# FFN weights dequantised by GpSimd and ScalarE alone: two exact 16-bit products per weight instead of a product, a cast and a subtraction

## The chip, the cores and the metric

The kernel runs on the eight cores of one Trainium2 chip. Each core takes half of the token tiles (128 tokens each) of one of the four sequences; all cores run the same program on the same weights. The metric is the device time of the slowest core in microseconds, as the median of several runs.

## The reference

The input x is [4, 1024, 512]. It is normalised per token, and the result xn feeds two branches:

```
xn = layernorm(x)
s  = attention(xn): 16 heads of 32, ALiBi bias, causal; then @ Wo + bo
w_gu, w_down = dequant(gate_up_packed, gate_up_scales), dequant(down_packed, down_scales)
gate, up = split(xn @ w_gu.T);  h = silu(gate) * up;  y = h @ w_down.T
g  = silu(y / rms(y))
out = x + s * g
```

`dequant` takes a four-bit code per weight, looks up one of sixteen values (0, 0.5, 1, 1.5, 2, 3, 4, 6 and their negatives) and multiplies it by a 16-bit float scale that 128 weights of one output row share. The FFN is 512 -> 2 x 1408 -> 512.

## The kernel before, in words

**Numbers.** Matmuls run on 16-bit floats, but every operand is kept as two of them, hi and lo, whose sum is the value. A product of two operands is three matmuls (hi*hi, hi*lo, lo*hi), written by `products` (line 677 of the profile).

**Stages.** A prologue (`PROLOGUE`, line 154) turns eight token tiles of xn, makes V for all heads and Q and K for the first four, and dequantises the first batch of FFN weights. Then comes a loop of 66 steps. In step s TensorE writes the scores of step s + 2, transposes the exponentials of step s - 1 (line 669), multiplies those of step s - 2 with V (line 764), and runs a piece or two of "filler" (line 677): gate, up and, later, Q and K of the next four heads and the down projection y. Four steps make a head, with scores 256, 1024, 512 and 768 wide; the first 256-wide scores of a head (line 744, bank `shorts`) are issued two steps ahead of its first step. `fill_plan` deals the filler out by cost: two pieces per step, one in some, and a piece is four matmuls of 512 columns. Counted from one head's first scores to the next's, the plan holds 7, 8, 8, 7, 8, 8, 7, 8, 8, 7 and 8 pieces, and then eight of which three belong to y and are shorter.

**The other engines in a step.** VectorE: the masked maximum of the next step's scores (line 1058, which writes the scores to SBUF too), the lo halves of the transposed exponentials (line 1009), the gate's and up's products (lines 1081, 1086), once a head a read of the output (`head_out`). ScalarE: the exponential (line 871), the hi halves (line 847), tanh of the gate (line 897), the hi half of h (line 913), Q and K with their biases (lines 859, 866). GpSimd: lo halves of Q, K (line 565) and h (line 602), the end of `head_out` (lines 590, 594). Every engine works through its own list in the order of the code; semaphores order them against each other. SP issues all DMAs from one queue, in order.

**FFN weights.** They are dequantised in 35 units of 128 rows by 512 columns (`dec`, numbered d; the four units of the batch with two tiles are 256 wide). Nine batches of three or four units share one decode: VectorE (`decode`, lines 1032 to 1045) shifts and masks the packed words into bytes that read as fp8 numbers, in two halves in two steps (`bits_at`). Then, per unit, in step `dec_at`:

1. GpSimd, `dec_scaled` (line 577), one step ahead: the fp8 numbers times the scales, to a 32-bit buffer `staged` (two of them).
2. ScalarE, `dec_to_hi` (line 881): the 16-bit hi half.
3. VectorE, `dec_to_lo` (line 1116): `staged` minus hi, the lo half.
4. SP, `turn_weights` (line 514): a transposing DMA of both halves to the matmul operand, one step later.

Units 0 to 3 are made in the prologue, units 4 to 15 in steps 2 to 5 and 8 to 15, 16 to 19 in steps 22 to 25, 20 to 23 (256 wide) in 29 to 32, 24 to 27 in 34 to 37, and the last seven in 39 to 42 and 44 to 46. There are four row buffers (`ROWS`), so unit d may be written once unit d - 4 is turned. The first gate pieces, in step 0, need units 0 to 3 turned (`weights_ready`). SP loads Q and K of each head, four DMAs each (`load_heads`, lines 489 and 496), which wait for the lo halves of Q and K from GpSimd.

```
DEC_SCALE = F_SCALE * 2.0 ** 14
dec_rows = [x_region[:, n * 512:(n + 1) * 512].bitcast(F16).rearrange("p (c n) -> p c n", c=2) for n in range(ROWS)]
LO_BY_DVE = [True for d in range(DECS)]
```

## Time and profile before

| | us |
|---|---|
| median of 3 runs (257.85 to 272.6) | 259.15 |
| the profiled execution | 257.43 |
| its span on the slowest core (253.1 to 255.6 over the eight) | 255.6 |
| PE busy in it | 239.0 (93%) |
| DVE busy | 207.5 (81%) |
| ACT busy | 166.6 (65%) |
| POOL busy | 108.2 (42%) |

PE is TensorE, DVE VectorE, ACT ScalarE, POOL GpSimd, SPq the DMA queue of SP. The busy shares are means over stages with different bounds, so the question in each stage is which engine the others wait for. An instruction's start is not held up by the end of the one before it on the same engine alone: in the order of time consecutive starts can lie closer than one duration.

### The profile page before, as it was taken

What the parts mean: (1) busy time and instruction counts of PE and PEld (TensorE: products, weight loads), DVE (VectorE), ACT (ScalarE), POOL (GpSimd) and SP (SyncE); (2) the same over time, 40 slices, a digit from 0 to 9 for tenths busy, and PEclk for the clock granted to TensorE, in tenths of its full rate; (3) what the DMA queues carried; (4) which work ended last, traced back from release to release, by engine and by line L of the source; (5) the groups of instructions that cost most, each with busy time, mean ns of one, the idle gap of its engine ahead of it and who ended that gap; (6) DMA issues with size and microseconds to landing.
All of it is one profiled execution on the core that took longest, in us unless ns stands there. A gap on an engine that the chain in (4) does not pass through costs nothing.

```text
span 255.6 us, 5247 instructions; the slowest of 8 cores (253.1 to 255.6 us)
## 1 busy us (share of the span) xinstructions
PE 239.0 (93%) x1813; PEld 138.6 (54%) x1813; DVE 207.5 (81%) x448; ACT 166.6 (65%) x295; POOL 108.2 (42%) x122
## 2 busy tenths in 40 slices
PE   6889999599897988999999999999999999999993
PEld 2344444255563554566575655655666666666541
DVE  4669966658999999978989999999898668777245
ACT  2533565358897677867866896878676578678220
POOL 2016786105537362343540774626540340306683
PEclk9999999889999999999999999999999999999998
DMA  6998334426363636332463313574889320310004
GB/s 173 271 303 227 104 60 98 102 60 94 90 76 83 122 90 128 84 113 64 90 99 71 73 39 75 117 149 105 88 111 186 110 53 13 99 65 4 1 3 164
DMA packets 49803, 25.93 MB, mean 101 GB/s; under 512 B 38128, under 2 KB 44400, under 8 KB 49648
## 3 DMA queue, kind: packets, MB, share of 16 engines
q1 hardware_dynamic: 49776, 25.59, 45.8%
q8 instruction: 15, 0.25, 0.4%
q14 instruction: 12, 0.10, 0.1%
HBM read 9.58 MB, written 1.05 MB: 42 GB/s over the span
## 4 chain that ended last, share of the span: by engine, by line
PE 68%; DVE 16%; issue 6%; DMA 4%; ACT 3%; SPq 1%; DVEq 0%; ACTq 0%
PE work L677 40%; PE pt L669 12%; PE ops L764 5%; DVE pt_sb L1009 4%; PE longs L744 3%; DVE x_region L1116 3%; DMA h_region<-in_wqkv 3%; DVE scores_sb L1058 3%; PE longs L778 2%; PE shorts L744 2%; DMA wgu_sb<-x_region 1%; PE work L778 1%; PE shorts L778 1%; DVE code_bits L1040 1%; ACT tf L859 1%
## 5 line engine op out<-in xcount | busy, mean ns | idle before, releaser
L847 ACT ACTIVATE pt_sb<-pt 128x512 f16<-128x512 f32 (+1 forms) x96 | 46.9, 523 | 32.6 <-PE pt L669 32.2
L677 PE MATMUL work<-xT,wgu_sb 128*128 128x512 f16 x264 | 64.1, 384 | 2.7 <-DMA wgu_sb<-x_region 2.7
L1009 DVE SCALAR_TENSOR_TENSOR pt_sb<-pt,pt_sb 128x512 f16<-128x512 f32 (+1 forms) x96 | 54.6, 596 | 14.4 <-ACT pt_sb L847 14.1
L871 ACT ACTIVATE scores_sb<-scores_sb,mn 128x256 f32<-128x256 f32 (+1 forms) x64 | 53.1, 829 | 11.8 <-DVE mn L1058 11.4
L577 POOL TENSOR_TENSOR x_region<-code_bits,scales_f 128x512 f32<-128x512 fp8e5 (+1 forms) x35 | 36.6, 1052 | 28.5 <-DVE x_region L1116 25.1
L669 PE MATMUL pt<-ident,scores_sb 128*128 128x128 f32 x320 | 46.1, 274 | 0.9 <-DVE pt_sb L1009 0.6
L669 PEld LDWEIGHTS pt<-ident,scores_sb 128*128 128x128 f32 x320 | 37.1, 141 | 12.9 <-issue 5.3
L677 PEld LDWEIGHTS work<-xT,wgu_sb 128*128 128x128 f16 x264 | 24.2, 98 | 26.8 <-DVE vals L1074 3.1
L677 PE MATMUL work<-xT,wqkv_sb 128*128 128x512 f16 x144 | 34.2, 379 | 0.6 <-issue 0.6
L1058 DVE CUSTOM_DVE_ANT_0 scores_sb<-longs,dist 128x1024 f32<-128x1024 f32 (+1 forms) x32 | 34.6, 1082 | 0.0
L677 PE MATMUL work<-wqkv_sb,h_region 128*128 128x512 f16 x132 | 31.4, 379 | 0.0
L602 POOL TENSOR_TENSOR h_region<-th,h_region 128x512 f16<-128x512 f32 x11 | 13.0, 1183 | 43.2 <-ACT h_region L913 43.2
L764 PEld LDWEIGHTS ops<-vals,pt_sb 128*128 128x128 f16 x640 | 27.9, 97 | 4.6
L764 PE MATMUL ops<-vals,pt_sb 128*128 128x66 f16 x640 | 29.8, 193 | 0.0
L1116 DVE TENSOR_TENSOR x_region<-x_region 128x512 f16<-128x512 f32 (+1 forms) x35 | 27.6, 790 | 1.9 <-ACT x_region L881 1.9
L565 POOL TENSOR_TENSOR qk_nat<-tf,qk_nat 128x512 f16<-128x512 f32 x12 | 14.8, 1231 | 16.8 <-ACT qk_nat L866 16.8
L881 ACT CAST x_region<-x_region 128x512 f16<-128x512 f32 (+1 forms) x35 | 20.8, 594 | 0.9 <-POOL x_region L577 0.8
L677 PEld LDWEIGHTS work<-xT,wqkv_sb 128*128 128x128 f16 x144 | 13.3, 98 | 14.3 <-issue 0.8
L677 PE MATMUL work<-wqkv_sb,xT 128*128 128x512 f16 x84 | 18.9, 379 | 1.1 <-DVE xT L1007 1.1
L1058 DVE CUSTOM_DVE_ANT_0 scores_sb<-shorts,dist 128x256 f32<-128x256 f32 (+1 forms) x32 | 17.6, 548 | 2.9 <-PE shorts L744 2.9
L677 PEld LDWEIGHTS work<-wqkv_sb,h_region 128*128 128x128 f16 x132 | 12.0, 98 | 11.6
L744 PE MATMUL longs<-k,q 128*128 128x512 f16 x64 | 17.7, 359 | 0.3 <-DVE mn L1058 0.2
(79 smaller groups left out, 274.6 us busy)
## 6 DMA issues: line engine op xcount, KB each, us to landing
k<-qk_nat SPq DMA_DIRECT2D x64, 64.0 KB, 2.0
h_region<-in_wqkv SPq DMA_DIRECT2D x12, 256.0 KB, 8.4
q<-qk_nat SPq DMA_DIRECT2D x64, 32.0 KB, 1.8
x_region<-in_x SPq DMA_DIRECT2D x3, 512.0 KB, 9.4
x_region<-in_wo SPq DMA_DIRECT2D x1, 1024.0 KB, 7.4
x_region<-in_x SPq DMA_DIRECT2D x1, 1024.0 KB, 6.8
out<-x_region SPq DMA_DIRECT2D x4, 256.0 KB, 2.1
code_region<-in_gu_packed SPq DMA_DIRECT2D x1, 704.0 KB, 7.9
```

What stands on the lines that cost most here:

```text
L565: nc.gpsimd.tensor_tensor(qk_nat[:, buf, 1, cols], tf[:, i % 2, :], qk_nat[:, buf, 0, cols], ALU.subtract).then_inc(qk_lo, 1)
L577: nc.gpsimd.tensor_tensor(staged[:, d % 2, 0:dec_width(d)].rearrange("p (t n) -> p t n", n=P), made, scales, ALU.mult).then_inc(dec_made, 1)
L669: mm = nc.tensor.transpose(pt[u % 2][:, i * P:(i + 1) * P], source(i), ident[:, :])
L677: mm = nc.tensor.matmul(dst, *terms[i], start=(i == 0), stop=(i == n - 1))
L744: mm = nc.tensor.matmul(slots[s % 2][:, c:e], q4[:, h % 2, i * P:(i + 1) * P], k4[:, h % 2, c:e], start=True, stop=True)
L764: mm = nc.tensor.matmul(dst, pt_sb[:, place, c, b * P:(b + 1) * P], vals[:, t, h, :], start=(t == 0 and c == 0), stop=(t == 2 * i + 1 and ...
L847: nc.scalar.activation(dst, src, ACT.Copy, scale=scale).then_inc(unit_hi, 1)
L871: nc.scalar.activation(scores_of[n], scores_of[n], ACT.Exp, bias=mn[:, s % 4:s % 4 + 1], scale=-1.0).then_inc(exp_done, 1)
L881: nc.scalar.copy(dec_rows_of(d, 0), staged[:, d % 2, 0:dec_width(d)]).then_inc(dec_hi, 1)
L1009: nc.vector.scalar_tensor_tensor(out=dst, in0=src, scalar=scale, in1=hi, op0=ALU.mult, op1=ALU.subtract).then_inc(unit_lo, 1)
L1058: nc.vector.tensor_tensor_reduce(scores_of[n], slots[s % 2][:, 0:WIDTH[n]], dist[:, S - WIDTH[n]:S], -SLOPES[s // QT] / QK_SCALE ** 2, 3e3 ...
L1116: nc.vector.tensor_tensor(dec_rows_of(d, 1), staged[:, d % 2, 0:dec_width(d)], dec_rows_of(d, 0), ALU.subtract).then_inc(dec_lo[1], 1)
```

## The change

The scale is cut to a shorter 16-bit float whose last two bits are zero (VectorE, `cut_scales`, an AND on the bits), and the rest of it is kept as a second scale; GpSimd turns both to 32 bits. A four-bit value times the cut scale fits 16 bits without rounding, and so does its product with the rest. So hi is value times cut scale and lo is value times rest, and nothing has to be subtracted. Even units are made by GpSimd in one product of 2 x 512 outputs, odd ones by ScalarE in eight activations of 128 columns (four blocks for hi and four for lo) whose scale is read from memory. VectorE no longer takes part, and the buffer `staged` is gone. In the prologue the four units stand closer together and SP turns all four ahead of the first head's loads.

```diff
     PROLOGUE = [("x", 0), ("x", 1), ("v", 0), ("v", 1), ("x", 2), ("x", 3), ("v", 2), ("v", 3), ("x", 4), ("x", 5),
-                ("qk", 0), ("x", 6), ("x", 7), ("dec", 0), ("v", 4), ("dec", 1), ("qk", 1), ("dec", 2), ("qk", 2),
-                ("v", 5), ("dec", 3), ("v", 6), ("v", 7)]
+                ("qk", 0), ("x", 6), ("x", 7), ("dec", 0), ("dec", 1), ("v", 4), ("dec", 2), ("dec", 3), ("qk", 1),
+                ("qk", 2), ("v", 5), ("v", 6), ("v", 7)]
...
-    LO_BY_DVE = [True for d in range(DECS)]
+    MAKER = ['act' if d % 2 else 'pool' for d in range(DECS)]
...
+        def dec_free(engine, d):
+            engine.wait_ge(codes, batch_of[d] + 1)
+            engine.wait_ge(scales_done, 1)
+            if d >= ROWS:
+                engine.wait_ge(dec_turned[d % ROWS], turned_count(d - ROWS))
+            else:
+                engine.wait_ge(unit_full, unit["x", 3] + 1)
...
-            turn_weights(0)
-            turn_weights(1)
+            for d in range(first_dec[1]):
+                turn_weights(d)
             load_heads(0)
-            turn_weights(2)
-            turn_weights(3)
             load_heads(1)
...
-            def dec_scaled(d):
...
+            def make_dec(d):
+                dec_free(pool, d)
+                no = dec_width(d) // P
+                nc.gpsimd.tensor_tensor(
+                    dec_rows[d % ROWS][:, :, 0:dec_width(d)].rearrange("p c (t n) -> p c t n", n=P),
+                    dec_codes(d).unsqueeze(1).broadcast_to([P, 2, no, P]),
+                    dec_scales(d).unsqueeze(3).broadcast_to([P, 2, no, P]), ALU.mult).then_inc(dec_made["pool"], 1)
...
-            nc.gpsimd.tensor_scalar(scales_f32[:, :], scales_in[:, :], DEC_SCALE, None, ALU.mult).then_inc(scales_done, 1)
-            dec_scaled(0)
-            dec_scaled(1)
-            qk_to_lo(0)
-            dec_scaled(2)
-            qk_to_lo(1)
-            dec_scaled(3)
-            qk_to_lo(2)
+            pool.wait_ge(scales_short, 1)
+            nc.gpsimd.tensor_scalar(scales_f32[:, 0, :], scales_cut[:, :], DEC_SCALE, None,
+                                    ALU.mult).then_inc(scales_short, 1)
+            nc.gpsimd.tensor_tensor(scales_f32[:, 1, :], scales_in[:, :], scales_cut[:, :],
+                                    ALU.subtract).then_inc(scales_short, 1)
+            pool.wait_ge(scales_short, 3)
+            nc.gpsimd.tensor_scalar(scales_f32[:, 1, :], scales_f32[:, 1, :], DEC_SCALE, None,
+                                    ALU.mult).then_inc(scales_done, 1)
+            for d in range(first_dec[1]):
+                if MAKER[d] == "pool":
+                    make_dec(d)
+            for i in range(3):
+                qk_to_lo(i)
...
-            def dec_to_hi(d):
...
+            def make_dec(d):
+                dec_free(act, d)
+                for c in range(2):
+                    for n in range(dec_width(d) // P):
+                        mm = nc.scalar.activation(dec_rows_of(d, c)[:, n * P:(n + 1) * P], dec_codes(d)[:, n, :],
+                                                  ACT.Copy, scale=dec_scales(d)[:, c, n:n + 1])
+                mm.then_inc(dec_made["act"], 1)
...
                 if k >= 2:
-                    dve.wait_ge(dec_made, first_dec[k - 1])
+                    for maker in sorted(set(MAKER)):
+                        if maker in MAKER[:first_dec[k - 1]]:
+                            dve.wait_ge(dec_made[maker], MAKER[:first_dec[k - 1]].count(maker))
...
-            def dec_to_lo(d):
...
+            def cut_scales():
+                dve.wait_ge(scales_loaded, 32)
+                nc.vector.tensor_scalar(scales_cut[:, :].bitcast(U32), scales_in[:, :].bitcast(U32), 0xFFFCFFFC, None,
+                                        ALU.bitwise_and).then_inc(scales_short, 1)
```

ScalarE's list in the prologue, before, from the first QK piece (`tf`, `qk_nat`) on; `vals` is V's hi half, `x_region` a unit's hi half, `wqkv_sb` a weight's hi half:

```order
L859 ACTIVATE tf<-work,colb,col 128x512
L866 CAST qk_nat<-tf 128x512
L847 ACTIVATE xT<-pt 128x4x128 x2
L881 CAST x_region<-x_region 128x512
L892 ACTIVATE vals<-work 128x16x32
L881 CAST x_region<-x_region 128x512
L859 ACTIVATE tf<-work,colb,col 128x512
L866 CAST qk_nat<-tf 128x512
L881 CAST x_region<-x_region 128x512
```

The same place with the change (line numbers are those of the changed file):

```order
L862 ACTIVATE tf<-work,colb,col 128x512
L869 CAST qk_nat<-tf 128x512
L850 ACTIVATE xT<-pt 128x4x128 x2
L881 ACTIVATE x_region<-code_bits,scales_f 128x128 x8
L894 ACTIVATE vals<-work 128x16x32
L881 ACTIVATE x_region<-code_bits,scales_f 128x128 x8
L862 ACTIVATE tf<-work,colb,col 128x512
L869 CAST qk_nat<-tf 128x512
```

Units 1 and 3 now stand ahead of the second QK piece, sixteen instructions where two casts were.

SP's queue at the end of the prologue, before (`wgu_sb` is the turned weights, `q` and `k` a head's loads):

```order
L514 DMA_TRANSPOSE wgu_sb<-x_region 128x8x128 x2
L489 DMA q<-qk_nat 32x512 x4
L496 DMA k<-qk_nat 32x1024 x4
L514 DMA_TRANSPOSE wgu_sb<-x_region 128x8x128 x2
L489 DMA q<-qk_nat 32x512 x4
```

The same place with the change:

```order
L527 DMA_TRANSPOSE wgu_sb<-x_region 128x8x128 x4
L502 DMA q<-qk_nat 32x512 x4
L509 DMA k<-qk_nat 32x1024 x4
L502 DMA q<-qk_nat 32x512 x4
L509 DMA k<-qk_nat 32x1024 x4
```

The transposes of units 2 and 3 moved ahead of the first head's loads.

ScalarE's list in steps 3 to 5 of the loop, before (units 5 and 6):

```order
L871 ACTIVATE scores_sb<-scores_sb,mn 128x768
L847 ACTIVATE pt_sb<-pt 128x512
L859 ACTIVATE tf<-work,colb,col 128x512
L866 CAST qk_nat<-tf 128x512
L881 CAST x_region<-x_region 128x512
L871 ACTIVATE scores_sb<-scores_sb,mn 128x256
L847 ACTIVATE pt_sb<-pt 128x512
L847 ACTIVATE pt_sb<-pt 128x256
L881 CAST x_region<-x_region 128x512
L871 ACTIVATE scores_sb<-scores_sb,mn 128x1024
```

The same place with the change:

```order
L874 ACTIVATE scores_sb<-scores_sb,mn 128x768
L850 ACTIVATE pt_sb<-pt 128x512
L862 ACTIVATE tf<-work,colb,col 128x512
L869 CAST qk_nat<-tf 128x512
L881 ACTIVATE x_region<-code_bits,scales_f 128x128 x8
L874 ACTIVATE scores_sb<-scores_sb,mn 128x256
L850 ACTIVATE pt_sb<-pt 128x512
L850 ACTIVATE pt_sb<-pt 128x256
L874 ACTIVATE scores_sb<-scores_sb,mn 128x1024
```

An odd unit's eight instructions stand between one step's QK reads and the next step's exponential; an even unit leaves ScalarE's list altogether.

## Rows read from the trace of the kernel before

**Rows 1.** Busy time cut at heads: stretch, its length, then PE, PEld, DVE, ACT, POOL.
```profile
54.44:66.59 12.15, 10.94 (x95) 6.58 (x94) 10.16 (x24) 10.38 (x19) 3.61 (x4) 1.00 0.47 82
66.59:79.75 13.16, 11.58 (x99) 7.11 (x99) 12.62 (x28) 10.83 (x21) 7.04 (x8) 1.00 0.49 76
79.75:92.91 13.16, 12.20 (x99) 7.03 (x99) 13.13 (x28) 9.60 (x18) 6.45 (x8) 1.00 0.57 109
92.91:105.22 12.31, 11.39 (x94) 6.47 (x95) 12.21 (x27) 9.43 (x17) 5.23 (x6) 1.00 0.57 117
...
116.66:128.03 11.37, 11.37 (x100) 7.17 (x99) 10.32 (x21) 8.77 (x16) 5.49 (x6) 1.00 0.39 83
128.03:138.54 10.51, 10.51 (x96) 6.77 (x94) 9.59 (x25) 7.44 (x14) 3.13 (x5) 1.00 0.52 89
...
150.09:162.51 12.42, 12.01 (x99) 7.01 (x98) 12.32 (x30) 9.90 (x18) 6.25 (x8) 1.00 0.44 92
...
173.51:185.10 11.59, 11.59 (x99) 7.10 (x100) 10.90 (x25) 8.37 (x15) 6.58 (x8) 1.00 0.72 103
```

**Rows 2.** Order of time, PE, loop's start: start, duration, line, operation, [idle before].
```profile
45.16 0.27 PE L744 MATMUL shorts<-k,q 128*128 128x256 f16 x1
...
48.54 3.02 PE L677 MATMUL work<-xT,wgu_sb 128*128 128x512 f16 x8 [2.68 <-DMA wgu_sb<-x_region]
...
55.42 1.89 PE L677 MATMUL work<-xT,wqkv_sb 128*128 128x512 f16 x8
```

**Rows 3.** Busy time of 48 to 56 us; after POOL's the granted clock.
```profile
48.00:56.00 8.00, 7.46 (x33) 3.92 (x34) 3.29 (x8) 3.46 (x6) 0.00 (x0) 0.79 0.24 61
```

**Rows 4.** Groups of instructions: line, operation, count | busy, mean ns | idle before.
```profile
L577 POOL TENSOR_TENSOR x_region<-code_bits,scales_f 128x512 f32<-128x512 fp8e5 x31 | 33.9, 1097 | 28.5 <-DVE x_region L1116 25.1 <-DVE code_bits L1045 3.4
L1116 DVE TENSOR_TENSOR x_region<-x_region 128x512 f16<-128x512 f32 x31 | 24.8, 800 | 1.4 <-ACT x_region L881 1.4
L881 ACT CAST x_region<-x_region 128x512 f16<-128x512 f32 x31 | 19.2, 619 | 0.8 <-POOL x_region L577 0.8
L577 POOL TENSOR_TENSOR x_region<-code_bits,scales_f 128x256 f32<-128x256 fp8e5 x4 | 2.8, 706 | 0.0
```

**Rows 5.** Order of time, POOL, the scales before the first unit.
```profile
28.00 0.84 POOL L628 TENSOR_SCALAR scales_f<-scales_in 128x132 f32<-128x132 f16 x1
```

**Rows 6.** Order of time, ACT, four instructions in a row from 147 us.
```profile
147.11 0.62 ACT L866 CAST qk_nat<-tf 128x512 f16<-128x512 f32 x1
147.63 0.40 ACT L881 CAST x_region<-x_region 128x256 f16<-128x256 f32 x1
147.94 1.15 ACT L871 ACTIVATE scores_sb<-scores_sb,mn 128x1024 f32<-128x1024 f32 x1
148.99 0.36 ACT L847 ACTIVATE pt_sb<-pt 128x256 f16<-128x256 f32 x1
```

**Rows 7.** Order of time, DVE: end of the first decode, first maximum.
```profile
30.14 0.43 DVE L1045 TENSOR_SCALAR code_bits<-code_bits 128x512 uint32<-128x512 uint32 x1
...
47.55 0.41 DVE L1058 CUSTOM_DVE_ANT_0 scores_sb<-shorts,dist 128x256 f32<-128x256 f32 x1
```

**Rows 8.** Order of time, ACT, before the loop: last X halves, second QK piece.
```profile
30.29 1.08 ACT L847 ACTIVATE xT<-pt 128x512 f16<-128x512 f32 x2
...
35.00 0.78 ACT L859 ACTIVATE tf<-work,colb,col 128x512 f32<-128x512 f32 x1 [1.49 <-PE work L677]
```

**Rows 9.** SP's queue, K of the first head; and the page's DMA issues (to landing).
```profile
40.47 2.49 SPq L496 DMA_DIRECT2D k<-qk_nat  x4
...
k<-qk_nat SPq DMA_DIRECT2D x64, 64.0 KB, 2.0
```

**Rows 10.** Order of time at 77 us: a POOL operation and the DVE one beside it.
```profile
77.26 1.19 POOL L602 TENSOR_TENSOR h_region<-th,h_region 128x512 f16<-128x512 f32 x1 [2.49 <-ACT h_region L913]
...
77.35 1.65 DVE L1116 TENSOR_TENSOR x_region<-x_region 128x512 f16<-128x512 f32 x1
```

More of the change, by code:

```diff
@@ L424, in dec_rows_of, with made, dec_codes @@
             return dec_rows[d % ROWS][:, c, 0:dec_width(d)]
-        def lo_made(d):
-            return dec_lo[LO_BY_DVE[d]], sum(LO_BY_DVE[e] == LO_BY_DVE[d] for e in range(d + 1))
+        def made(d):
+            return dec_made[MAKER[d]], MAKER[:d + 1].count(MAKER[d])
         def turned_count(d):
             return 16 * sum(1 + (dec_width(e) < 4 * P) for e in range(d % ROWS, d + 1, ROWS))
-        def dec_blocks(d):
+        def dec_codes(d):
             k = batch_of[d]
@@ L438, in dec_blocks, with dec_scales @@
             _, _, no, ng = batches[k]
-            made = code_bits[:, k % 2, 0:no * ng, :, :].bitcast(F8).rearrange("p (t g) q b -> p g t (q b)", g=ng)[:, g, :, 0:256:2]
+            return code_bits[:, k % 2, 0:no * ng, :, :].bitcast(F8).rearrange(
+                "p (t g) q b -> p g t (q b)", g=ng)[:, g, :, 0:256:2]
+        def dec_scales(d):
+            k = batch_of[d]
             at = scale_at[k]
-            scales = scales_f32[:, at:at + no * ng].rearrange("p (t g) -> p g t", g=ng)[:, g, :]
-            return made, scales.unsqueeze(2).broadcast_to([P, no, P])
+            _, _, no, ng = batches[k]
+            return scales_f32[:, :, at:at + no * ng].rearrange("p c (t g) -> p g c t", g=ng)[:, d - first_dec[k], :, :]
+        def dec_free(engine, d):
[5 more added lines that the diff above has]
+                engine.wait_ge(unit_full, unit["x", 3] + 1)
         block = ctx.enter_context(nc.Block())
@@ L638, in _ @@
             for s in range(LAST + 1):
-                if s - 1 in dec_at and not LO_BY_DVE[dec_at[s - 1]]:
-                    dec_to_lo(dec_at[s - 1])
-                if s + 1 in dec_at:
-                    dec_scaled(dec_at[s + 1])
                 for kind, i in ENDED[s]:
@@ L649, in _ @@
                     nc.gpsimd.tensor_scalar(bo_sb, bo_sb, V_SCALE * W_SCALE, None, ALU.mult).then_inc(bias_done, 1)
+                if s in dec_at and MAKER[dec_at[s]] == "pool":
+                    make_dec(dec_at[s])
                 if s in (LAST - 3, LAST - 2):
@@ L961, in _ @@
                     out_to_hi(OUT_STEP[s])
-                if s in dec_at:
-                    dec_to_hi(dec_at[s])
+                if s in dec_at and MAKER[dec_at[s]] == "act":
+                    make_dec(dec_at[s])
                 if s == LAST:
@@ L1193, in _ @@
                     out_to_lo(OUT_STEP[s])
-                if s in dec_at and LO_BY_DVE[dec_at[s]]:
-                    dec_to_lo(dec_at[s])
                 if s == LAST:
```

43 lines of the change are left out of this document (8 added, 35 removed).

## The prediction

> **What bounds the kernel now.** The first view to read is the table of busy time cut at the heads of the loop. TensorE issues the first 256-wide scores of a head every four steps, and the stretch from one of them to the next is one head. In [rows 1] the columns to compare are the length of the stretch and the busy times of PE, DVE and ACT. The heads at 116.66 and 128.03 us show PE busy from end to end: 11.37 us is what TensorE needs for a head with eight pieces of filler work, and 10.51 us for one with seven. The plan of fillers gives 7, 8, 8 and 7 pieces to the four heads from 54.44 to 105.22 us, so TensorE alone would need 10.51 + 11.37 + 11.37 + 10.51 = 43.8 us there. They take 50.8. In three of these four heads DVE is busy 12.62 of 13.16, 13.13 of 13.16 and 12.21 of 12.31 us, so VectorE sets the pace. The head at 150.09 us is alike (12.32 of 12.42). Elsewhere PE is the bound. So VectorE work that goes is worth something in four or five of the twelve heads, at most 7.0 us in the first four and about 1.0 at 150, and nothing in the others.
>
> The second view is the order of time at the start of the loop. TensorE's first matmuls on FFN weights start at 48.54 us after 2.68 us of waiting for the transposed weights, and eight of them take 3.02 us, where eight of the same shape take 1.89 us seven microseconds later [rows 2]. The granted clock of 48 to 56 us is 0.79, where the stretches around it have 1.00 [rows 3]. So a late weight costs TensorE 2.7 us of waiting and about 1.1 us at the lower of its two levels (1.2 instead of 2.4 GHz).
>
> **The change, part by part.** One unit is a 512-column row of weights. Before, it costs GpSimd a product of 1.097 us, ScalarE a cast of 0.619 us and VectorE a subtraction of 0.800 us [rows 4]. There are 35 units, 31 of them full: 4 come before the loop, 31 in it.
>
> VectorE loses all 35 subtractions. In the first four heads it loses three, two, four and three (12 x 0.8 = 9.6 us with their stalls), which leaves it about 8 to 10.5 us per head. That is under TensorE's 10.51 to 11.37, so VectorE stops being the bound.
>
> GpSimd makes 18 units in one product of 1024 outputs. From 256 to 512 outputs its product grows from 0.706 to 1.097 us [rows 4], so 1024 should take 1.9 us (2.2 if it were just twice the row). 18 x 1.9 is 34 us against 33.9 + 2.8 = 36.7 before: no difference, and GpSimd is busy 7 us of 13 at most [rows 1]. Its two more small operations on the scales stand before the first unit (0.84 us for the one there now [rows 5]) and cost about 1.4 us there, counted below.
>
> ScalarE is the term that decides. It loses 35 casts and makes 17 units in eight 128-wide blocks each, 128 instructions in all since two units are half as wide. No row shows a 128-wide product with a scale read from memory. What a row in a queue costs is the distance between starts. In [rows 6] a 512-wide cast takes 0.52 us until the next start (147.11 to 147.63) and a 256-wide one 0.31, so an element costs 0.82 ns and an instruction without an operand 0.10 us. The exponential, which reads a bias from memory as the new product reads its scale, takes 1.05 us for 1024 (147.94 to 148.99), so 0.21 us and the elements. From below, a block is 0.10 + 0.105 = 0.205 us and a unit 1.6 us. From above, a block hides nothing of its own duration: the exponential's 1.15 us less 0.84 for its elements is 0.31, with the 128 elements 0.415, and the unit 3.3 us. I take the exponential's distance, 0.315 us per block and **2.5 us per unit**, since that row has the same kind of operand.
>
> The rows show starts overlapping: the 256-wide cast lasts 0.40 us and the next instruction starts after 0.31 [rows 6]. Against the change speaks the Trainium skill, page "VectorE: DVE Perf Modes", section "The TRN2 errata — SBUF-src ops pay a fixed extra latency per instruction": the latency is exposed between instructions, so many small tiles each pay it, and tiles of 512 and more are advised. Taken at its word it gives the full duration per block, the slower rival below; the overlap in this trace says part of it is hidden.
>
> So the first four heads become, by ScalarE's busy time less 0.52 per cast plus 2.5 per odd unit: 10.38 - 2.1 + 5.0 = 13.3, 10.83 - 1.0 + 2.5 = 12.3, 9.60 - 2.1 + 5.0 = 12.5, 9.43 - 1.0 + 2.5 = 10.9. The sum is 49.0 against 50.8. **ScalarE becomes the bound** in three heads that VectorE bound before. In front of them ScalarE idles (3.46 us busy of 8 [rows 3]), which gives back some 0.7; the rest of its run-ahead, about a step, is what keeps single bursts of 2.5 us from reaching TensorE. Value: -2.0 us of a possible -7.0. Later: the heads at 116.66 and 150.09 get 8.77 - 2.1 + 5.0 = 11.7 against 11.37, and 9.90 - 2.1 + 5.0 = 12.8 against 12.42, that at 173.51 8.37 - 1.6 + 5.0 = 11.8 against 11.59. These three lose some 0.3 each; the remaining heads have two, one or no odd unit and gain what VectorE gives back (about 0.9 together). Sum of the later part: 0.
>
> Start of the loop. The codes are ready at 30.6 us [rows 7], now some 0.2 later behind the cut of the scales; ScalarE is free at 31.4 [rows 8] and the scales are ready at about the same time. GpSimd makes units 0 and 2 from 31.2 to 35.1, ScalarE unit 1 from 31.4 to 33.9, then a V read, then unit 3 to 36.9. All four transposes stand before any head's loads in SP's queue, so they are issued by 38.2, and the weights are there before 42: the wait of 2.68 us goes. Late instead is the read of the second QK piece, which stands behind unit 3 on ScalarE: 36.9 instead of 35.00 [rows 8]. GpSimd's residues of it end at 39.4, and SP issues the first head's four Q loads from then (2.5 us), then its four K loads (2.49 us, before at 40.47) to 44.4, and K lands 2.0 us later [rows 9]: at 46.4 us instead of before TensorE asks at 45.16 [rows 2]. So scores start 1.2 us late, and the first gate pieces at 47.1 instead of 48.54. That is -1.4. TensorE's gap shrinks to 1.2 us; if its clock then stays at its higher level, another -1.1. VectorE's first maximum (47.55 [rows 7]) is ready in time, having four subtractions less ahead. Value: -2.5, between 0 (unit of 3.3 us: everything behind unit 3 slips 1.6 more) and -3.6 (unit of 1.6: no gap at all).
>
> New waits: VectorE's decode of batch k now waits for both makers of batch k-2, of which ScalarE's last comes earlier in VectorE's own order than the read it has already waited for; no cost. On ScalarE and GpSimd a unit waits until the row's buffer is turned, as the cast did; behind it on ScalarE stands the next exponential, and TensorE's transposes wait for that. The cast of before never idled for it, so none is priced.
>
> The sum is -2.5 - 2.0 + 0 = **-4.5 us**. The profiled execution took 257.43 us (span 255.6), so 252.9; the median of the runs shown is 1.7 above it, 259.15, and the same difference gives **254.6**, 1.7% less.
>
> **The rivals.** (A) Every block pays its whole duration: 3.3 us per odd unit. Then ScalarE needs 14.9, 13.1, 14.1 and 11.7 in the first four heads (53.8 against 50.8, +3.0), and 13.3, 14.4 and 13.4 in the three later ones (+5.7); less some 2 of run-ahead and with no gain at the start that is +6.7, **266 us, slower**. It decides from 3.2 us per unit. For it: blocks of 128, each with an operand from memory. Against it: all distances in [rows 6] are shorter than the durations. (B) ScalarE reads the scale for nothing: 1.6 us. Then its four heads are 11.5, 11.4, 10.7 and 10.0, with TensorE's own need where that is longer 44.8 (-6.0), the later heads -1.5 and the start -3.6: **248 us**. (C) VectorE is held by GpSimd's longer products. In [rows 10] a subtraction with both inputs in SBUF lasts 1.65 us, where its mean is 0.80, beside a GpSimd operation that began just before. A product of 1.9 us can hold the decode operations twice as long as one of 1.1. If each of the 14 halves of a decode in the loop is held 0.8 us more and ScalarE, near its limit, can't make up for a third of it, 4 of the 4.5 us go: **258.6 us**. Against it: the 35 subtractions, the most frequent victims, are gone.
>
> **How the numbers follow.** Forecast 0.57, A 0.11, B 0.13, C 0.19. A measurement of this kernel can tell about 2% from no change, so faster means under 253.97. The forecast, with some 2 us of spread around 254.6, has a third of its chance (0.20) below that; with B faster is 0.33. Slower is A, 0.11. Within 2% is the rest, 0.56. The range leaves out half of A and half of B: 249.5 to 261; the forecast's own is 251.5 to 258.
>
> **What would show it.** Distances of 0.3 us between starts of ScalarE's blocks and 2.5 us per odd unit; GpSimd's products near 1.9 us; no wait for weights before the first gate pieces and a gap of about 1 us before the first scores; in the first four heads ScalarE busy nearly throughout and VectorE at 8 to 10.5 us, stretches of about 12.6, 12.3, 12.5 and 11; ScalarE's busy time up by some 25 us (17 x 2.5 less 35 x 0.5). Wrong would be: blocks at 0.2 or 0.4 us, the first four heads shorter than 46 us or longer than 52, or a clock below 1.00 where the loop starts.

## The result, and the profile after

The changed kernel takes **260.64 us** (median of 9 runs, 258.54 to 275.12), the kernel before 258.73 in the same comparison. The ratio is 1.0095 with a 95% interval of 1.0063 to 1.0126: 0.95% slower, where 1.7% faster was forecast. Times here and below are medians of all executions, while the ratios leave out those, like the one of 275.12 us, in which the cores of a die showed a lower granted clock. The profiled execution took 260.69 us with a span of 258.9 on core 3; the span before was 255.6, on core 2.

**By heads.** The first view is the busy time of each engine from one head's first scores to the next's, on core 3 of the changed kernel: the first four heads, then the ninth to the eleventh. Heads are counted as in the prediction: the first is the stretch that begins at 54.44 us before and at 50.32 now. (The loop's very first scores come at 45.24, which is why some expectations call the scores at 50.32 those of the second head.) The columns are the stretch, its length, the busy times with instruction counts, TensorE's granted clock, the DMA share and GB/s.

```profile
core 3: us, PE busy (x) PEld busy (x) DVE busy (x) ACT busy (x) POOL busy (x), PEclk, DMA share, GB/s
50.32:62.30 11.98, 10.88 (x96) 6.67 (x94) 8.16 (x21) 10.34 (x22) 3.04 (x2) 1.00 0.37 82
62.30:75.07 12.77, 11.77 (x99) 7.03 (x99) 10.30 (x26) 12.44 (x30) 4.18 (x5) 1.00 0.34 72
75.07:89.20 14.13, 12.11 (x98) 7.13 (x99) 13.86 (x24) 13.56 (x36) 8.34 (x7) 1.00 0.72 109
89.20:101.19 11.99, 10.88 (x94) 6.70 (x95) 11.24 (x24) 10.98 (x23) 5.22 (x5) 1.00 0.57 116
...
146.68:158.14 11.46, 11.46 (x99) 7.09 (x98) 10.61 (x28) 10.07 (x22) 4.86 (x5) 1.00 0.25 60
158.14:176.43 18.29, 13.43 (x96) 7.99 (x95) 8.45 (x22) 10.98 (x28) 4.91 (x5) 0.81 0.56 99
176.43:188.33 11.90, 11.81 (x100) 7.18 (x98) 9.62 (x23) 11.19 (x28) 7.07 (x7) 1.00 0.48 101
```

Against [rows 1] three things stand out. The first head begins at 50.32 us and no longer at 54.44. The first four heads take 50.87 us together, as before (50.78). And the tenth head takes 18.29 us instead of 11.00, at a granted clock of 0.81. From the slowest core before (core 2) to the slowest now (core 3), 4.1 us are gained at the start, 0.1 lost in the first four heads and 7.3 in the tenth, and the rest cancels: +3.3 us, the difference of the spans.

**The start.** The order of time on TensorE, to be held against [rows 2]:

```profile
45.24 0.28 PE L747 MATMUL shorts<-k,q 128*128 128x256 f16 x1
...
45.80 1.89 PE L680 MATMUL work<-xT,wgu_sb 128*128 128x512 f16 x8
...
50.32 0.27 PE L747 MATMUL shorts<-k,q 128*128 128x256 f16 x1
```

The scores are not late. The first eight matmuls on FFN weights follow at once, with no wait, and take 1.89 us instead of 3.02. Over the eight cores the first head begins 3.1 us earlier on average (50.33 against 53.42).

**The units.** Two groups, which answer to [rows 4] (count, busy time in us and mean duration in ns, idle time ahead and what ended it):

```profile
L881 ACT ACTIVATE x_region<-code_bits,scales_f 128x128 f16<-128x128 fp8e5 x128 | 39.2, 393 | 3.9 <-DMA wgu_sb<-x_region 3.9
L580 POOL TENSOR_TENSOR x_region<-code_bits,scales_f 128x1024 f16<-128x1024 fp8e5 (+1 forms) x18 | 33.4, 1859 | 2.0 <-DVE code_bits L1050 1.2
```

The last column of the first row has what ScalarE's casts of units had not in [rows 4]: 3.9 us of idle time that the transposing DMA of a unit ended.

**The tenth head.** ScalarE's order of time on core 3:

```profile
151.61 2.44 ACT L881 ACTIVATE x_region<-code_bits,scales_f 128x128 f16<-128x128 fp8e5 x8
153.96 0.49 ACT L874 ACTIVATE scores_sb<-scores_sb,mn 128x256 f32<-128x256 f32 x1
...
156.61 0.62 ACT L915 CAST h_region<-th 128x512 f16<-128x512 f32 x1
161.16 2.44 ACT L881 ACTIVATE x_region<-code_bits,scales_f 128x128 f16<-128x128 fp8e5 x8 [3.92 <-DMA wgu_sb<-x_region]
163.50 0.71 ACT L874 ACTIVATE scores_sb<-scores_sb,mn 128x512 f32<-128x512 f32 x1
```

and TensorE's:

```profile
160.11 0.59 PE L747 MATMUL longs<-k,q 128*128 128x512 f16 x2
165.56 1.09 PE L672 MATMUL pt<-ident,scores_sb 128*128 128x128 f32 x4 [4.86 <-DVE pt_sb L1012]
...
167.34 3.60 PE L680 MATMUL work<-xT,wgu_sb 128*128 128x512 f16 x8
```

The eight activations at 161.16 are unit 27. They wait 3.92 us until unit 23, which used the same row buffer, has been turned. Behind them stands the next exponential, and TensorE's transposes need it: TensorE idles 4.86 us, and its granted clock falls:

```profile
core 3: us, PE busy (x) PEld busy (x) DVE busy (x) ACT busy (x) POOL busy (x), PEclk, DMA share, GB/s
...
152.00:160.00 8.00, 8.00 (x65) 4.95 (x64) 6.59 (x16) 5.16 (x14) 2.72 (x3) 1.00 0.51 80
160.00:168.00 8.00, 3.14 (x29) 2.24 (x28) 3.24 (x9) 6.20 (x15) 3.05 (x4) 0.77 0.46 100
168.00:176.00 8.00, 8.00 (x53) 4.19 (x52) 4.53 (x11) 4.35 (x12) 0.00 (x0) 0.80 0.53 101
```

Eight filler matmuls of 1.89 us take 3.60. In the whole tenth head TensorE is busy for 13.43 us; where nothing waits for a buffer (core 3 of e1 below) it is busy for 10.70 of 11.54 us. So of the 6.75 us between the two, 4.0 are more idle time and 2.7 longer busy time at the lower clock. The unit's wait is 0.5 to 3.9 us over the eight cores, and the tenth head takes 12.2 to 18.3 us accordingly; every other head agrees between cores to some hundredths.

**Why the buffer is late.** SP's queue on the same core:

```profile
135.12 2.43 SPq L509 DMA_DIRECT2D k<-qk_nat  x4
140.72 9.72 SPq L523 DMA_TRANSPOSE wgu_sb<-x_region  x6
150.49 2.42 SPq L502 DMA_DIRECT2D q<-qk_nat  x4
152.95 2.43 SPq L509 DMA_DIRECT2D k<-qk_nat  x4
155.43 2.48 SPq L523 DMA_TRANSPOSE wgu_sb<-x_region  x2
```

Units 20 to 23 are 256 wide and take two transposes each. The six of units 20 to 22, a head's eight loads and the two of unit 23 follow each other from 140.72 to 157.9, with no more than 1.2 us of waiting among them. But SP was done with the loads before at 137.55 and stood idle for 3.2 us: unit 20 wasn't made. GpSimd's order of time shows why:

```profile
129.02 0.46 POOL L594 TENSOR_TENSOR xo<-xo,bv_sb 128x128 f32<-128x128 f32 x1
137.29 1.16 POOL L602 TENSOR_TENSOR h_region<-th,h_region 128x512 f16<-128x512 f32 x1 [7.82 <-ACT h_region L915]
138.40 0.46 POOL L590 TENSOR_TENSOR xo<-ored,rsum 128x128 f32<-128x128 f32 x1
138.94 0.52 POOL L594 TENSOR_TENSOR xo<-xo,bv_sb 128x128 f32<-128x128 f32 x1
139.42 1.22 POOL L580 TENSOR_TENSOR x_region<-code_bits,scales_f 128x512 f16<-128x512 fp8e5 x1
```

GpSimd idles 7.82 us until ScalarE has made the hi half (line 915) whose residue (line 602, up piece 5) stands next, and only then makes unit 20. In the kernel before, `dec_scaled` stood a step earlier in GpSimd's list and ahead of the step's residues; the new `make_dec` stands in the unit's own step and behind them. On core 2 of the kernel before, GpSimd made units 20 and 21 ahead of that wait, and SP's chain followed its loads at once (138.89 and 2.49 make 141.38), 8.6 us ahead of the ninth head at 150.09 us:

```profile
132.51 1.19 POOL L577 TENSOR_TENSOR x_region<-code_bits,scales_f 128x256 f32<-128x256 fp8e5 x2
141.01 1.16 POOL L602 TENSOR_TENSOR h_region<-th,h_region 128x512 f16<-128x512 f32 x1 [7.30 <-ACT h_region L913]
```

```profile
138.89 2.49 SPq L496 DMA_DIRECT2D k<-qk_nat  x4
141.47 9.09 SPq L510 DMA_TRANSPOSE wgu_sb<-x_region  x6
```

Whether unit 20's place is the cause, and not only what stands beside it, two experiments on this head tell (e8 and e13).

### The profile page after: what moved, and what is told of

Its sections match the earlier page's. It is cut to its first block, busy times and chain, and to the rows that moved or that the text cites. A ratio compares the mean times of both kernels' runs of the same rounds, so it can differ in the third digit from the quotient of the medians.

```text
span 258.9 us, 5259 instructions; the slowest of 8 cores (252.6 to 258.9 us)
## 1 busy us (share of the span) xinstructions
PE 239.1 (92%) x1813; PEld 139.7 (54%) x1813; DVE 187.1 (72%) x414; ACT 183.7 (71%) x388; POOL 103.4 (40%) x107
## 4 chain that ended last, share of the span: by engine, by line
PE 65%; ACT 10%; DVE 8%; SPq 5%; DMA 5%; issue 5%; ACTq 0%; DVEq 0%
PE work L680 39%; PE pt L672 12%; PE ops L767 5%; ACT x_region L881 4%; PE longs L747 3%; DMA h_region<-in_wqkv 3%; SPq L523 2%; PE longs L781 2%; ACT pt_sb L850 2%; DMA wgu_sb<-x_region 2%; ACT scores_sb L874 2%; DVE pt_sb L1012 2%; DVE scores_sb L1063 2%; PE shorts L747 1%; ACT tf L862 1%
## 5 line engine op out<-in xcount | busy, mean ns | idle before, releaser
L672 PEld LDWEIGHTS pt<-ident,scores_sb 128*128 128x128 f32 x320 | 37.5, 142 | 19.2 <-issue 10.9
L881 ACT ACTIVATE x_region<-code_bits,scales_f 128x128 f16<-128x128 fp8e5 x128 | 39.2, 393 | 3.9 <-DMA wgu_sb<-x_region 3.9
L580 POOL TENSOR_TENSOR x_region<-code_bits,scales_f 128x1024 f16<-128x1024 fp8e5 (+1 forms) x18 | 33.4, 1859 | 2.0 <-DVE code_bits L1050 1.2
L574 POOL TENSOR_TENSOR qk_nat<-tf,qk_nat 128x512 f16<-128x512 f32 x12 | 14.2, 1184 | 32.5 <-ACT qk_nat L869 32.5
L680 PEld LDWEIGHTS work<-xT,wqkv_sb 128*128 128x128 f16 x144 | 13.3, 98 | 14.5 <-issue 0.8
L680 PEld LDWEIGHTS work<-wqkv_sb,h_region 128*128 128x128 f16 x132 | 12.0, 97 | 11.6
L590 POOL TENSOR_TENSOR xo<-ored,rsum 128x128 f32<-128x128 f32 x16 | 7.2, 450 | 23.2 <-DVE ored L1072 23.1
```

The source lines that it names most:

```text
L574: nc.gpsimd.tensor_tensor(qk_nat[:, buf, 1, cols], tf[:, i % 2, :], qk_nat[:, buf, 0, cols], ALU.subtract).then_inc(qk_lo, 1)
L580: nc.gpsimd.tensor_tensor(dec_rows[d % ROWS][:, :, 0:dec_width(d)].rearrange("p c (t n) -> p c t n", n=P), dec_codes(d).unsqueeze(1).broad ...
L672: mm = nc.tensor.transpose(pt[u % 2][:, i * P:(i + 1) * P], source(i), ident[:, :])
L680: mm = nc.tensor.matmul(dst, *terms[i], start=(i == 0), stop=(i == n - 1))
L881: mm = nc.scalar.activation(dec_rows_of(d, c)[:, n * P:(n + 1) * P], dec_codes(d)[:, n, :], ACT.Copy, scale=dec_scales(d)[:, c, n:n + 1])
```

## The experiments

Theory 1, the first one held: the loop has moved ahead by 4 us, SP hasn't, so unit 27 meets an unturned buffer. Theory 2: ScalarE simply has too much to do. Theory 3, that unit 20 stands in the wrong place of GpSimd's list, was formed only when theory 1 had fallen. The table has the lengths in us of the heads that differ, worked out from the starts of TensorE's 256-wide scores (over the cores where they disagree).

| kernel | head 1 | 2 | 3 | 4 | 9 | 10 | 11 | time | ratio to before (95%) |
|---|---|---|---|---|---|---|---|---|---|
| before | 12.2 | 13.2 | 13.2 | 12.3 | 12.4 | 11.0 | 11.6 | 257.4 to 258.7 | 1 |
| changed | 12.0 | 12.8 | 14.1 | 12.0 | 11.5 | 12.2 to 18.3 | 11.9 | 260.64 | 1.0095 (1.0063 to 1.0126) |
| e1_rows6 | 12.0 | 12.8 | 14.1 | 12.0 | 11.5 | 11.5 | 11.9 | 255.38 | 0.9896 (0.9859 to 0.9934) |
| e2_swap6 | 12.0 | 12.8 | 14.1 | 12.0 | 13.1 | 10.5 to 11.7 | 11.9 to 13.4 | 257.66 | 0.9988 (0.9957 to 1.0018) |
| e3_before_neworder | 12.2 | 13.2 | 13.2 | 12.3 | 12.4 | 11.0 | 11.6 | 255.69 | 0.9903 (0.9871 to 0.9935) |
| e4_oldorder | 12.0 | 12.8 | 14.1 | 12.0 | 11.5 | 11.9 to 15.9 | 11.9 | 264.83 | 1.0212 (1.0137 to 1.0286) |
| e5_rows6_split | 12.0 | 12.8 | 13.5 | 11.1 | 11.5 | 11.8 | 11.9 | 253.32 | 0.9827 (0.9767 to 0.9888) |
| e6_rows6_pool4_15 | 12.4 | 11.6 | 16.0 | 12.8 to 13.4 | 11.5 | 11.5 | 11.9 | 256.62 | 0.9955 (0.9927 to 0.9982) |
| e7_rows6_act4_15 | 13.4 | 14.9 to 16.6 | 16.2 | 16.6 | 11.5 | 11.5 | 11.9 | 266.11 | one run |
| e8_ahead | 12.0 | 12.8 | 14.1 to 14.5 | 11.0 | 11.5 | 11.5 to 12.0 | 11.5 to 11.9 | 254.83 | 0.9879 (0.9811 to 0.9946) |
| e10_ahead_split | 12.0 | 12.8 | 12.6 to 13.4 | 11.0 to 11.4 | 11.5 | 11.5 to 12.5 | 11.4 to 11.9 | 253.77 | 0.9836 (0.9810 to 0.9863) |
| e11_ahead_split_pool7 | 12.0 | 11.7 | 12.6 to 13.3 | 11.0 to 11.3 | 11.5 | 11.5 to 12.5 | 11.4 to 11.9 | 252.69 | 0.9804 (0.9777 to 0.9830) |
| e12_ahead_oldorder | 12.0 | 12.8 | 12.6 to 14.2 | 11.0 to 12.0 | 11.5 | 11.7 to 13.9 | 11.4 to 11.8 | 258.04 | 0.9998 (0.9964 to 1.0032) |
| e13_unit20 | 12.0 | 12.8 | 14.1 | 12.0 | 11.5 | 11.5 | 11.9 | 254.81 | 0.9886 (0.9851 to 0.9922) |

**Six row buffers.**

```diff
-ROWS = 4
+ROWS = 6
-                engine.wait_ge(unit_full, unit["x", 3] + 1)
+                engine.wait_ge(unit_full, unit["x", max(d, 3)] + 1)
+                        for d in range(DECS - ROWS, DECS):
+                            sp.wait_ge(dec_turned[d % ROWS], turned_count(d))
                         sp.dma_start(wo_in, wo).then_inc(wo_loaded, 16)
```

> The changed kernel with six row buffers instead of four, so that unit 27 uses the buffer of unit 21 and not that of unit 23. Theory 1 (ScalarE's unit 27 stands waiting for a buffer whose transposes SP issues late, with the next exponentials behind it): ScalarE's idle time ahead of unit 27 goes (3.92 us on the profiled core), the tenth head of the loop takes 11 to 12.5 us on every core instead of 12.2 to 18.3, and the slowest core comes to where core 5 of the changed kernel already is, which waited 0.5 us: a span of about 252.5, 253 to 255 us in all, 0.98 of the kernel before. Theory 2 (ScalarE's total work has become too much, the wait is only where it shows): tenth head and time stay, 260 us.

The wait is gone on every core, and with it about 5 us (ratio 0.990 instead of 1.010). ScalarE on core 3:

```profile
157.27 0.62 ACT L917 CAST h_region<-th 128x512 f16<-128x512 f32 x1
157.80 2.44 ACT L883 ACTIVATE x_region<-code_bits,scales_f 128x128 f16<-128x128 fp8e5 x8
160.15 0.71 ACT L876 ACTIVATE scores_sb<-scores_sb,mn 128x512 f32<-128x512 f32 x1
```

ScalarE has as much to do as in the changed kernel, so theory 2 falls for this head, which takes 11.54 us on every core. That the wait for the buffer is the loss is shown; why the buffer is late is not.

**The wait put on GpSimd.**

```diff
-    MAKER = ['act' if d % 2 else 'pool' for d in range(DECS)]
+    MAKER = ['act' if d % 2 != (24 <= d < 28) else 'pool' for d in range(DECS)]
```

> The changed kernel with four row buffers, but in the batch of units 24 to 27 GpSimd makes 25 and 27 and ScalarE 24 and 26; as many blocks on ScalarE. Theory 1: the wait for the turned buffer, some 4 us ahead of unit 27, now stands on GpSimd, where nothing that TensorE needs soon is queued behind it; ScalarE doesn't idle there, the tenth head takes 11 to 12.5 us and the time is that of six buffers within 1 us (253 to 255). Theory 2 (ScalarE's amount of work): 260 us. A third outcome, that GpSimd's wait holds a residue that is needed: tenth or eleventh head still 13 us or more, 256 to 259.

The wait for a buffer no longer lengthens the tenth head, but the ninth takes 13.1 us instead of 11.5. On ScalarE it now holds units 24 and 26, sixteen blocks, where it held unit 25 alone: one unit more costs 1.6 us there. On core 0 the tenth head is 10.5 us and the eleventh 13.4. So theory 1 gets its tenth head and not its time (257.66, where 253 to 255 were expected), and the amount of ScalarE's work does count, in another head than theory 2 had it.

**Old order ahead of the loop.**

```diff
-            for d in range(first_dec[1]):
-                turn_weights(d)
+            turn_weights(0)
+            turn_weights(1)
             load_heads(0)
+            turn_weights(2)
+            turn_weights(3)
             load_heads(1)
```

(and `PROLOGUE` and GpSimd's first residues as before)

> The changed kernel with the order of before ahead of the loop (SP's transposes 2 and 3 behind the first head's loads, the V read and QK pieces between the units): the units are still made by GpSimd and ScalarE. Theory 1: the first scores of the second head come 2.5 to 4 us later than in the changed kernel (53 to 54.5 instead of 50.3), ScalarE reaches unit 27 that much later and waits 0 to 1.5 us for it, the tenth head takes 11.5 to 13 us, and the time is 256 to 259 us: what the start had gained is what the wait took. Theory 2 (the wait has its own cause in the units' length): start lost and tenth head still 16 to 18 us, 263 to 265 us.

Theory 1 in this form falls. The start's gain is lost (the first head begins at 51.7 to 54.2 us), and the tenth head still takes up to 15.9: SP's chain comes later by as much as the loop, and on core 1, for instance, it again begins 6.0 us ahead of the ninth head (142.14 and 148.12). The time is in the range of this expectation's theory 2, which had only said that the wait has a cause in the units themselves.

**New order in the kernel before.** The same edit the other way round, with the units made in three operations and VectorE's four subtractions placed ahead of and behind the V read of token tile 4.

> The kernel before with only the order ahead of the loop changed (SP issues transposes 0 to 3 ahead of the first heads' loads, the four units are made one behind the other). The units are made as before, in three operations. Theory 1: part of the gain at the start is there (first scores of the second head at 51 to 53 instead of 54.4), SP's narrow transposes come no earlier than in the kernel before, and ScalarE's cast of unit 27, which did not idle before, now waits 1 to 3 us; the time is 256 to 260 us, no gain or a small one. Rival (the wait needs the new making of units): no wait ahead of the cast of unit 27, 254 to 256 us.

The first head begins at 49.7 to 51.5 us, 2.7 us earlier on average, nearly all of the start's gain of 3.1, and the tenth stays at 11.00: no wait, 0.990. Theory 1 had expected a wait here and is gone; the rival in its expectation held. The gain at the start belongs to the order, the wait to the new making of units. What the new making also changes is unit 20's place in GpSimd's list: theory 3.

**Products a step ahead in GpSimd's list.**

```diff
             for s in range(LAST + 1):
+                if s + 1 in dec_at and MAKER[dec_at[s + 1]] == "pool":
+                    make_dec(dec_at[s + 1])
                 for kind, i in ENDED[s]:
                     item(kind, i)
...
-                if s in dec_at and MAKER[dec_at[s]] == "pool":
-                    make_dec(dec_at[s])
```

> The changed kernel, four row buffers, start order kept; only the place of GpSimd's product in its queue is changed: a step earlier, ahead of the residues of that step, where the product of the kernel before stood. Theory 3 (unit 20's product stands behind the residue of the FFN's up piece 5, so SP's chain of narrow transposes begins 3 us late against the loop, stays late, and unit 27's buffer is not turned in time): SP's six narrow transposes begin at about 137.5 instead of 140.7 us, unit 27 does not idle, the tenth head takes 11 to 12 us, 255 to 256 us in all as with six buffers. Theory 1 in its first form (the loop has moved ahead of an SP that can't follow): SP no earlier, tenth head 12 to 18 us, 260 us.

254.83 us with four row buffers: theory 3 holds. The fourth head falls by 1.0 us as well, which theory 3 had not foreseen. There a decode operation of VectorE stood beside one of GpSimd's products in the changed kernel, and no longer does; the first row is the changed kernel's, the second that of e8, both on core 3:

```profile
94.01 2.02 DVE L1050 TENSOR_SCALAR code_bits<-code_bits 128x512 uint32<-128x512 uint32 x1
```

```profile
93.34 0.43 DVE L1050 TENSOR_SCALAR code_bits<-code_bits 128x512 uint32<-128x512 uint32 x1
```

**Unit 20 alone a step ahead.** The edit of e8, for d = 20 only.

> The changed kernel, four row buffers, with one instruction moved: GpSimd makes unit 20 a step earlier, ahead of the residue of up piece 5; every other product keeps its place. Theory 3 (the lateness of this one unit delays SP's whole chain of narrow transposes): SP's chain begins some 8.7 us before the ninth head instead of 6.0, unit 27 no longer idles by more than 0.5 us, the tenth head takes 11.5 to 12 us, the fourth stays at 12.0, time 255 to 256 us. If the gain of moving all products came from elsewhere (VectorE, the other units): tenth head 12 to 18 us and 259 to 261.

One moved instruction gives 254.81 us, a ratio of 0.989 instead of 1.010, with 11.5 us in the tenth head on all eight cores. GpSimd on core 3:

```profile
129.79 1.05 POOL L580 TENSOR_TENSOR x_region<-code_bits,scales_f 128x512 f16<-128x512 fp8e5 x1
137.66 1.16 POOL L602 TENSOR_TENSOR h_region<-th,h_region 128x512 f16<-128x512 f32 x1 [6.81 <-ACT h_region L917]
```

and SP:

```profile
135.48 2.43 SPq L509 DMA_DIRECT2D k<-qk_nat  x4
138.01 8.12 SPq L523 DMA_TRANSPOSE wgu_sb<-x_region  x6
...
151.11 2.48 SPq L523 DMA_TRANSPOSE wgu_sb<-x_region  x2
```

SP's chain follows its loads without a gap and begins 9.0 us ahead of the ninth head (which starts at 147.06), where it began 6.0 us ahead in the changed kernel (140.72 and 146.68). That settles the cause of the wait in the tenth head.

**Shorter products on GpSimd** (on six buffers).

```diff
-                nc.gpsimd.tensor_tensor(
-                    dec_rows[d % ROWS][:, :, 0:dec_width(d)].rearrange("p c (t n) -> p c t n", n=P),
-                    dec_codes(d).unsqueeze(1).broadcast_to([P, 2, no, P]),
-                    dec_scales(d).unsqueeze(3).broadcast_to([P, 2, no, P]), ALU.mult).then_inc(dec_made["pool"], 1)
+                for c in range(2):
+                    mm = nc.gpsimd.tensor_tensor(
+                        dec_rows_of(d, c).rearrange("p (t n) -> p t n", n=P), dec_codes(d),
+                        dec_scales(d)[:, c, :].unsqueeze(2).broadcast_to([P, no, P]), ALU.mult)
+                mm.then_inc(dec_made["pool"], 1)
```

> Six row buffers, and each product of 1024 outputs on GpSimd is issued as two of 512 (scale and rest one after the other); same values, two instructions of about 1.1 us for one of 1.9. Theory H (VectorE is held by GpSimd's long products in the first four heads, 50.9 us with six buffers): VectorE's held operations last at most 1.3 us instead of 2.0 to 2.2, the third head falls from 14.1 to about 13, the four heads to 49.5 to 50, time 254 to 254.5. Theory A (ScalarE's load sets these heads): no head changes by more than 0.2 us, 255.4. Against both: two products occupy GpSimd longer (2.2 for 1.9), VectorE loses the same time in more pieces, nothing changes or 0.5 us is lost.

Against six buffers alone the third head falls by 0.64, the fourth by 0.87, the four together to 49.4, and the time by about 2 to 253.32. The hold on VectorE (an instruction that lasts longer than its like because a GpSimd operation runs beside it) is real, but the gain in the third head is about half of what was expected. In the changed kernel VectorE's order of time has, in the third head,

```profile
75.57 2.17 DVE L1001 SCALAR_TENSOR_TENSOR wqkv_sb<-h_region,wqkv_sb 128x512 f16<-128x512 f32 x1
...
80.34 0.68 DVE L1001 SCALAR_TENSOR_TENSOR wqkv_sb<-h_region,wqkv_sb 128x512 f16<-128x512 f32 x1
...
85.99 2.00 DVE L1038 TENSOR_SCALAR code_bits<-code_region 128x256 uint32<-128x256 uint32 x1
```

beside two products on GpSimd that began just ahead of the held instructions:

```profile
75.29 1.91 POOL L580 TENSOR_TENSOR x_region<-code_bits,scales_f 128x1024 f16<-128x1024 fp8e5 x1
...
85.88 1.96 POOL L580 TENSOR_TENSOR x_region<-code_bits,scales_f 128x1024 f16<-128x1024 fp8e5 x1
```

With the products cut in two, the instructions that took 2.17 and 2.00 us take 1.31 and 1.13 (core 5), but the one that took 0.68 now takes 1.50: part of the hold only moves.

**GpSimd or ScalarE alone in the first four heads** (on six buffers).

```diff
-    MAKER = ['act' if d % 2 else 'pool' for d in range(DECS)]
+    MAKER = ['act' if d % 2 and not 4 <= d < 16 else 'pool' for d in range(DECS)]
```

> Six row buffers, and GpSimd makes all of units 4 to 15, those of the first four heads; ScalarE loses six units of 2.4 us there (48 blocks). Theory A (ScalarE's load sets the first four heads): they take 11 to 11.7 us each, 45 us instead of 50.9, and the time is 250 us. Theory H (VectorE held by GpSimd): six more products hold VectorE; VectorE stays busy nearly throughout and the four heads take 50 to 53 us, 255 to 257. Both halves true: some 48 to 49 us, 253.

> Six row buffers, and ScalarE makes all of units 4 to 15; GpSimd makes no product in the first four heads. Theory H: VectorE's operations are no longer held (the 2.0 us ones last 1.2 or less) and its busy time per head falls to 9 to 11 us; ScalarE then needs 15 to 18 us per head and sets them. Theory A: the heads lengthen by what six units cost (6 x 2.34 = 14 us in all, about 65 us), VectorE's durations stay as they are.

(e7 has `d % 2 or 4 <= d < 16`.) The third head of e6, then of e7, on core 3 of each, busy times as in the first view:

```profile
73.90:89.88 15.98, 12.11 (x98) 7.15 (x99) 12.94 (x24) 7.65 (x14) 12.54 (x9) 1.00 0.54 92
```

```profile
78.30:94.46 16.16, 12.96 (x99) 6.95 (x99) 11.75 (x23) 16.16 (x47) 3.58 (x4) 1.00 0.46 94
```

With GpSimd alone the four heads take 52.7 us, within theory H's range, but not for its reason alone: in the third head a decode on VectorE waits 3.0 us for GpSimd's product. With ScalarE alone they take 61 us (62.8 on three cores), less than the 65 expected, with ScalarE busy for 16.16 of 16.16 us in the third head, and the second decode operation is free of holds in the first four heads:

```profile
L1040 DVE TENSOR_SCALAR code_bits<-code_region 128x256 uint32<-128x256 uint32 x3 | 0.9, 285 | 0.0
```

These take 285 ns each, against 2.00 us for the one held above. Not every hold is gone: two other VectorE instructions still last 1.52 and 1.29 us, where 1.2 at most was expected. The split between two makers is better than either alone, and in the changed kernel the third head is near the limit of VectorE and ScalarE at once (13.86 and 13.56 of 14.13 us).

**Both repairs, and one unit less on ScalarE.** e10 is e8 with the products of e5; e11 has unit 7 on GpSimd too (`d % 2 and d != 7`).

> The changed kernel with GpSimd's products a step ahead in its queue and each cut into two of 512 outputs; four row buffers. If the two repairs touch different heads they add up: third head 13.5 and fourth 11.0 us (14.1 and 12.0 in the changed kernel), tenth head 11.5 to 11.8, time 253 to 254.2 us, 0.982 of the kernel before. If VectorE's hold was a matter of where the product stood rather than how long it is, the third head stays at 14.1 and the time at 254.8.

> The same, and GpSimd makes unit 7 too, the odd unit of the second head. If ScalarE's 2.4 us set that head, it falls from 12.8 to 11.6 us and the time by 1.2, to about 252.3; if GpSimd's work holds VectorE as much as ScalarE gains, no change.

The repairs add up in part (253.77): the third head gains 0.7 to 1.6 us, the fourth no more than with e8 alone. The tenth head takes up to 12.5 us, where 11.8 at most was expected. On core 0, where it is longest, a product now waits on GpSimd for its turned buffer and starts beside a decode on VectorE:

```profile
166.22 2.07 POOL L581 TENSOR_TENSOR x_region<-code_bits,scales_f 128x512 f16<-128x512 fp8e5 x2 [5.30 <-DMA wqkv_sb<-x_region]
```

```profile
166.30 1.08 DVE L1043 TENSOR_SCALAR code_bits<-code_region 128x192 uint32<-128x192 uint32 x1
```

VectorE's next maximum comes later for it, and the first scores of the eleventh head wait 0.8 us. On core 1 the same product starts at 163.92, ahead of the decode, and the head takes 11.54. Unit 7 was what set the second head: 11.65 us instead of 12.77. **252.69 us, 0.980 (0.978 to 0.983) of the kernel before, is the best version found**, ahead of both kernels.

**The new making alone.** e8 with the order of before ahead of the loop.

> The changed kernel with GpSimd's products a step ahead, but with the order of before ahead of the loop. It leaves the new making alone, without the start's gain and without the wait of unit 27. If the start is worth what the order alone gave in the kernel before (2.5 us) and the wait is gone, the first scores of the second head come at 52 to 54.4 us, the tenth head takes 11.5 us, and the time is 257 to 258, the new making alone 0 to 1 us better than the kernel before. If the making were worth the 2 us that were forecast for the first four heads, 255.5 to 256.

Ratio 0.9998. The tenth head takes 11.7 to 13.9 us, where 11.5 was expected. On core 0 ScalarE still waits 1.9 us for unit 27's buffer, so unit 20's place alone doesn't rule the wait out; on the other seven cores ScalarE waits for no buffer. On core 7, the slowest, the first four heads take 49.9 us, 0.9 less than before, and the tenth 12.5, 1.5 more; there a product of GpSimd again meets a decode on VectorE, which takes 1.77 us. So the making gains something in the first four heads, not the 2 us of the forecast, and loses as much later.

## Why the prediction was wrong

**The wait for a turned buffer was not priced.** This is the step that failed: "The cast of before never idled for it, so none is priced", together with "18 x 1.9 is 34 us against 33.9 + 2.8 = 36.7 before: no difference" for GpSimd. The second counted GpSimd's time and not its place in the list. The text that introduced the kernel even says that the product stood "one step ahead"; the prediction didn't ask what it means that it no longer does. It named what stood behind the waiting instruction on ScalarE, but not what stood ahead of the one that fed it on GpSimd. A head that was to gain or lose nothing became 7.3 us longer on the profiled core: 0.5 of that is there without the wait too (11.54 against 11.00), 4.0 are TensorE's idle time and 2.7 the lower clock, as the filler at 1.89 and 3.60 us shows. With unit 20 moved (e13) the kernel is 1.1% faster than before. None of the prediction's signs of being wrong points at this: blocks, first four heads (50.9, between its 46 and 52) and clock at the start are where it wanted them.

**The first four heads: -2.0 forecast, +0.1 measured.** ScalarE is busy for 10.34, 12.44, 13.56 and 10.98 us against 13.3, 12.3, 12.5 and 10.9: 47.3 in all against 49.0. The first head has one odd unit in it where two were counted. The second bears out "ScalarE becomes the bound" (unit 7 off it: -1.1). In the first no engine is busy throughout, and what makes its 11.98 us stays open. In the third and fourth rival C was at work: VectorE, expected at 8 to 10.5 us, was busy for 13.86 and 11.24, and shorter products take 0.64 and 0.87 us off them. "The most frequent victims are gone" was true, but decode operations held for 1.6 to 1.7 us take their place. In the fourth head the place of the products does the same as their length: a step ahead and uncut, they let it fall by 1.0 us (e8), and both repairs together bring no more (e10). C's 258.6 us lies nearest to the measured time, but that is luck: C had its loss in the first four heads, and the larger part of the miss is the tenth. The range for VectorE was also too low by its own sum: with two subtractions less, 12.62 us become 11.0 in the second head.

The Trainium skill, page "SBUF — State Buffer", section "Who interferes with whom", says that a VectorE instruction with both inputs in SBUF, or one in a two-port mode, and a GpSimd operation that reads SBUF lock each other out, and that the later one stands until the first is done. The trace agrees: the VectorE operation that starts at 85.99 us ends at 87.99, GpSimd's product, begun at 85.88, at 87.84.

**The start: -2.5 forecast, -3.1 on average and -4.1 on the slowest core measured.** The mechanism held, but "scores start 1.2 us late" didn't: SP had issued K's loads by 43.75 us and not by 44.4, and the scores start at 45.24. The order alone gives nearly all of the gain (e3).

**Right:** 2.5 us per unit on ScalarE (2.34 from start to next), 1.9 us for GpSimd's product, the clock at 1.00 where the loop starts. So rival A, every block at its full duration (3.3 us), was wrong, and B, a scale read for nothing (1.6), as well. With A falls the prediction's reading of the Trainium skill, page "VectorE: DVE Perf Modes", section "The TRN2 errata — SBUF-src ops pay a fixed extra latency per instruction", as the full duration per block: a block lasts 393 ns, and in a row the next starts after 293. The Trainium skill, page "ScalarE: Activation LUTs", section "What ACT_TABLE_LOAD costs", gives 186 ns + 0.833 per column, 93 more for an operand in memory, and an overlap of about 93 in a row. An estimate by it is 386 ns for a block alone, 293 in a row and 2.34 us for a unit; the trace agrees, with 393 ns for a block and 2.34 us from 161.16 to 163.50.

**Later heads: 0 forecast.** Apart from the tenth they cancel, in part by luck: the ninth gained 1.0 where 0.3 was to be lost, the eighth lost 0.3 where nothing was, and the sixth and the eleventh lost 0.3 to 0.4 as forecast.

## What to carry to other kernels

When two steps of a pipeline are merged into one, compare the place of the merged instruction in its engine's list and not only its duration: an instruction moved behind one that waits inherits the wait, and whatever follows in a queue without slack, here SP's transposes, carries it on. Ask of each buffer when it is free, for the unit with the slowest way out (here the narrow ones with two transposes each) and not for the usual one. And measure a change of order and a change of work apart: here the first was worth 1% in the kernel before, and the second nothing until a misplaced instruction, too long a product and one unit on the wrong engine were found; with all of these the two give 2%.
